# Gated cross-attention with a routed feed-forward: the row buffer's fill, the first loads and two small transposes are placed elsewhere

### What does this kernel compute?

```python
# x: (16, 100, 512)   ctx: (16, 722, 512)   16 heads of 32, mask all zero or -1e9
q = layernorm(x) @ Wq.T + bq;  k = ctx @ Wk.T + bk;  v = ctx @ Wv.T + bv
attn = softmax(q @ k.T / sqrt(32) + mask)            # per batch and head
x = x + tanh(g_xattn) * ((attn @ v) @ Wo.T + bo)
h = layernorm(x)
gates = softmax(h @ gate_w + gate_b)                 # 8 experts, top 2 of each token
# each token's two experts: gelu(gelu(h w1 + b1) w2 + b2) w3 + b3, weighted by the gates
x = x + tanh(g_ffn) * sum_of_two(gate * expert(h))
```

### What was edited?

Each of the eight fills of the row buffer waits for a count of scores (1, 7, 13, ... 43; a batch makes 32). The first loads change their order, Wk and Wv come in halves, and each half is split by itself. The gates' tanh runs first. Keys of the first context half begin on half of the weights' rows. The waits for small tensors are separate ones. The next weights wq and wo, the mask and the second context are loaded in another order. In the body, the transposes of x2 and of xn stand behind the heads' last transpose of their group, and the key unit ahead of it is halved. The reciprocal is taken of 4 columns, then spread by a copy.

```diff
             for e in range(E):
+                pool.wait_ge(scored, 6 * e + 1)
                 pool.dma_start(xs_dram[e * REGION:(e + 1) * REGION, :].rearrange("(t p) d -> p t d", p=P),
...
-            sp.dma_start(x_ln[:], x[0]).then_inc(xln_loaded, 16)
-
-            sp.dma_start(wo_sb[:], wk.rearrange("(t p) n -> p t n", p=P)).then_inc(raw_loaded[0], 16)
-            load_ctx(0, 0)
+            def load_weights(dst, src, loaded):
+                for k in range(2):
+                    rows = slice(k * D // 2, (k + 1) * D // 2)
+                    sp.dma_start(dst[:, 2 * k:2 * k + 2, :],
+                                 src[rows, :].rearrange("(t p) n -> p t n", p=P)).then_inc(loaded[k], 16)
+
             sp.dma_start(gates_raw[:, 0:1], spread(g_x, P)).then_inc(gates_loaded, 16)
             sp.dma_start(gates_raw[:, 1:2], spread(g_f, P)).then_inc(gates_loaded, 16)
+            load_weights(wo_sb, wk, raw_loaded[0])
+            load_ctx(0, 0)
             sp.dma_start(bk_sb[:], bk).then_inc(bk_loaded, 16)
-            sp.dma_start(wq_sb[:], wv.rearrange("(t p) n -> p t n", p=P)).then_inc(raw_loaded[1], 16)
+            load_weights(wq_sb, wv, raw_loaded[1])
             load_ctx(0, 1)
-            sp.dma_start(bv_sb[:], spread(bv, TT)).then_inc(small_loaded, 16)
-            sp.dma_start(bq_sb[:], bq).then_inc(small_loaded, 16)
+            sp.dma_start(bv_sb[:], spread(bv, TT)).then_inc(bv_loaded, 16)
+            sp.dma_start(x_ln[:], x[0]).then_inc(xln_loaded, 16)
+            sp.dma_start(bq_sb[:], bq).then_inc(bq_loaded, 16)
+            sp.wait_ge(ctx_lo, 2)
+            load_ctx(1, 0)
+            sp.wait_ge(w_lo, 4)
+            sp.dma_start(wq_sb[:], wq.rearrange("(t p) n -> p t n", p=P)).then_inc(wq_loaded, 16)
+            sp.dma_start(mask_sb[:], mask[0]).then_inc(mask_loaded, 16)
+            sp.dma_start(wo_sb[:], wo.rearrange("(t p) n -> p t n", p=P)).then_inc(wo_loaded, 16)
+            sp.wait_ge(ctx_lo, 4)
+            load_ctx(1, 1)
+            sp.dma_start(x_res[:], x[0]).then_inc(xres_loaded, 16)
             sp.dma_start(gw_sb[:], gw.rearrange("(t p) n -> p t n", p=P)).then_inc(small_loaded, 16)
...
                 transpose_probs(b, 5)
                 if n is not None:
-                    keys(b, n, 3, 0)
+                    keys(b, n, 3, 0, FRONT)
                 transpose_probs(b, 6)
+                if n is not None:
+                    keys(b, n, 3, 0, BACK)
+                transpose_probs(b, 7)
                 if t is not None:
                     transpose_x2(b, t)
-                transpose_probs(b, 7)
...
                 transpose_probs(b, 9)
                 if n is not None:
-                    keys(b, n, 2, 1)
+                    keys(b, n, 2, 1, FRONT)
                 transpose_probs(b, 10)
                 if n is not None:
+                    keys(b, n, 2, 1, BACK)
+                transpose_probs(b, 11)
+                if n is not None:
                     transpose_xn(b, n)
-                transpose_probs(b, 11)
...
             pe.wait_ge(w_lo, 1)
-            for m in range(DT):
-                keys(PRO, 0, m, 0)
+            pe.wait_ge(ctx_lo, 1)
+            keys(PRO, 0, 0, 0, FRONT)
+            keys(PRO, 0, 1, 0, FRONT)
             pe.wait_ge(w_lo, 2)
+            pe.wait_ge(ctx_lo, 2)
+            keys(PRO, 0, 0, 0, BACK)
+            keys(PRO, 0, 1, 0, BACK)
+            keys(PRO, 0, 2, 0)
+            keys(PRO, 0, 3, 0)
+            pe.wait_ge(w_lo, 4)
...
-            pe.wait_ge(wq_wo_loaded, 32)
+            pe.wait_ge(wq_loaded, 16)
             queries(PRO)
-            pe.wait_ge(small_loaded, 16 * 5)
...
+                copy_probs(b, 6)
                 if n is not None:
                     keys_high(b, 1 - odd, 3, 0)
-                copy_probs(b, 6)
+                copy_probs(b, 7)
                 if t is not None:
                     copy_transposed(b, "X2T", x2t)
-                copy_probs(b, 7)
...
-                nc.vector.reciprocal(recip_sum[:],
-                                     exp_sum[:, at].rearrange("s (h a) -> s h a", a=1).broadcast_to([S, HQ, HD])).then_inc(recip_ready, 1)
+                nc.vector.reciprocal(recip[:], exp_sum[:, at]).then_inc(recip_made, 1)
+                dve.wait_ge(recip_made, DT * b + g + 1)
+                nc.vector.tensor_copy(recip_sum[:], recip[:].rearrange("s (h a) -> s h a", a=1).broadcast_to([S, HQ, HD])
+                                      ).then_inc(recip_ready, 1)
```

More of the change, by code:

```diff
@@ L140, in attention @@
     bk_loaded = sem("bk_loaded")
+    bv_loaded = sem("bv_loaded")
+    bq_loaded = sem("bq_loaded")
     small_loaded = sem("small_loaded")
     gates_loaded = sem("gates_loaded")
-    raw_loaded = [sem("wk_loaded"), sem("wv_loaded")]
-    wq_wo_loaded = sem("wq_wo_loaded")
+    raw_loaded = [[sem(f"{w}_loaded_{k}") for k in range(2)] for w in ("wk", "wv")]
+    wq_loaded = sem("wq_loaded")
+    wo_loaded = sem("wo_loaded")
     w_hi = sem("w_hi")
@@ L176, in attention @@
     pt_copied = sem("pt_copied")
+    recip_made = sem("recip_made")
     recip_ready = sem("recip_ready")
@@ L223, in attention @@
         exp_sum = sb(mem, "exp_sum", [S, H])
+        recip = sb(mem, "recip", [S, HQ])
         recip_sum = sb(mem, "recip_sum", [S, HQ, HD])
@@ L360, in _ @@
             sp.dma_start(bo_sb[:], spread(bo, S)).then_inc(small_loaded, 16)
[L361 to L369, removed]
             sp.wait_ge(xn_ready, 1)
@@ L417, in keys @@
             def keys(body, n, m, half, cs=range(DT)):
-                if m == 0:
+                if m == 0 and (half == 1 or n > 0):
                     pe.wait_ge(ctx_lo, 4 * n + 2 * half + 2)
@@ L497, in project_o @@
                     after_unit(body, "A3")
+                    pe.wait_ge(wo_loaded, 16)
                 for c in cs:
@@ L513, in router_logits @@
                 bank, ready = bank_for(body, "LG")
+                pe.wait_ge(small_loaded, 16 * 3)
                 after_unit(body, "X2T")
@@ L770, in body @@
                 exps(b, 11)
+                copy_probs(b, 10)
                 if n is not None:
                     keys_high(b, 1 - odd, 2, 1)
-                copy_probs(b, 10)
+                copy_probs(b, 11)
                 if n is not None:
                     copy_transposed(b, "XT", xt)
-                copy_probs(b, 11)
                 if after is not None:
@@ L794, in body, with weights_high @@
                 copy_probs(b, 15)
-            def weights_high(k):
-                act.wait_ge(raw_loaded[k], 16)
-                nc.scalar.activation((wk_hl, wv_hl)[k][0][:], (wo_sb, wq_sb)[k][:], ACT.Copy).then_inc(w_hi, 1)
+            def weights_high(w, k):
+                act.wait_ge(raw_loaded[w][k], 16)
+                at = slice(2 * k, 2 * k + 2)
+                nc.scalar.activation((wk_hl, wv_hl)[w][0][:, at, :], (wo_sb, wq_sb)[w][:, at, :], ACT.Copy).then_inc(w_hi, 1)
+            act.wait_ge(gates_loaded, 32)
+            nc.scalar.activation(gate_x[:], gates_raw[:, 0:1], ACT.Tanh).then_inc(gates_ready, 1)
+            nc.scalar.activation(gate_f[:], gates_raw[:, 1:2], ACT.Tanh).then_inc(gates_ready, 1)
             nc.scalar.preload_act_table_set("natural_log_exp_and_others")
-            weights_high(0)
+            weights_high(0, 0)
             ctx_high(0, 0)
+            weights_high(0, 1)
             ctx_high(0, 1)
-            weights_high(1)
             act.wait_ge(pads_zero, PADS)
             act.wait_ge(bk_loaded, 16)
-            rstd_start(0, 0)
+            weights_high(1, 0)
+            weights_high(1, 1)
             keys_high(PRO, 0, 0, 0)
+            keys_high(PRO, 0, 1, 0)
             ctx_high(0, 2)
-            keys_high(PRO, 0, 1, 0)
             ctx_high(0, 3)
@@ L813, in _ @@
             keys_high(PRO, 0, 3, 0)
+            rstd_start(0, 0)
             for m in range(DT):
@@ L821, in _ @@
             copy_transposed(PRO, "XT", xt)
[L822 to L825, removed]
             queries_high(0)
@@ L1142, in body, with weights_low @@
                 recips(b, 3)
[L1144 to L1147, removed]
+            def weights_low(w, k):
+                dve.wait_ge(w_hi, 2 * w + k + 1)
+                hi, lo = (wk_hl, wv_hl)[w]
+                at = slice(2 * k, 2 * k + 2)
+                nc.vector.tensor_tensor(lo[:, at, :], (wo_sb, wq_sb)[w][:, at, :], hi[:, at, :].bitcast(F32),
+                                        ALU.subtract).then_inc(w_lo, 1)
             nc.vector.memset(bank_rows[96:TT, 4:6, 0:3 * S], 0.0).then_inc(pt_zero, 1)
-            weights_low(0)
+            weights_low(0, 0)
             ctx_low(0, 0)
+            weights_low(0, 1)
             ctx_low(0, 1)
-            norm_in(0)
-            weights_low(1)
             dve.wait_ge(bk_loaded, 16)
+            weights_low(1, 0)
+            weights_low(1, 1)
             keys_low(PRO, 0, 0, 0, 0)
+            keys_low(PRO, 0, 0, 1, 0)
             ctx_low(0, 2)
-            keys_low(PRO, 0, 0, 1, 0)
```

(7 more changed lines are left out.)

### Where does the old version spend its time?

The page is one execution under the profiler, slowest core; times in us unless marked ns, Lnnn a source line. Parts: engine busy times, 40 slices in busy tenths (PEclk is TensorE's granted clock), DMA queues, the critical chain, the costliest instruction groups (busy, mean ns, idle before and its releaser), DMA issues. The chain is left out here.

```text
span 1952.9 us, 40258 instructions
## 1 busy us (share of the span) xinstructions
PE 1828.0 (94%) x15680; PEld 1596.4 (82%) x15680; DVE 1091.6 (56%) x2825; ACT 918.9 (47%) x1728; POOL 172.5 (9%) x195
## 2 busy tenths in 40 slices
PE   5599999999999999999998649999999999999997
PEld 5587888788888888888886448888999999999997
DVE  3266666666666666666764320000677777776773
ACT  2255555555555555555654311222555555554552
POOL 2000000000000000000000001011111111111211
PEclk9799999999999999999998669999999999999999
DMA  9921112111211121112100069996576666667772
GB/s 358 388 69 29 54 36 59 29 55 35 59 30 54 35 59 35 49 35 59 43 10 24 14 233 399 359 342 234 178 217 210 209 210 210 209 215 215 210 209 49
DMA packets 110394, 269.73 MB, mean 138 GB/s; under 512 B 14484, under 2 KB 30868, under 8 KB 110257
## 3 DMA queue, kind: packets, MB, share of 16 engines
q1 hardware_dynamic: 95792, 225.46, 34.6%
q0 software_dynamic: 14464, 42.35, 7.8%
HBM read 221.10 MB, written 46.66 MB: 137 GB/s over the span
## 5 line engine op out<-in xcount | busy, mean ns | idle before, releaser
L696 ACT ACTIVATE probs<-probs,neg_max 100x722 f32<-100x722 f32 x256 | 227.6, 890 | 91.3 <-DVE neg_max L920 91.3
L913 DVE CUSTOM_DVE_ANT_0 probs<-bank_rows,mask_sb 100x361 f32<-100x361 f32 x512 | 240.5, 526 | 49.4 <-PE bank_rows L467 46.4
L1690 DVE TENSOR_TENSOR w_low<-stage,w_high 128x1024 fp32r<-128x1024 f32 x192 | 233.2, 1225 | 48.0 <-ACT w_high L1622 47.2
L477 PEld LDWEIGHTS bank_rows<-ident,probs 100*120 100x120 f32 (+1 forms) x1536 | 171.5, 161 | 69.3 <-issue 44.6
L477 PE MATMUL bank_rows<-ident,probs 100*120 100x100 f32 (+1 forms) x1536 | 193.4, 264 | 31.1 <-ACT p_t L701 25.2
L701 ACT ACTIVATE p_t<-bank_rows 121x600 f32<-121x600 f32 x256 | 171.9, 672 | 104.2 <-PE bank_rows L477 101.4
L1527 PE MATMUL bank_rows<-h_high,w_low 128*128 128x256 f32 x768 | 217.4, 283 | 0.0
L1527 PE MATMUL bank_rows<-h_high,w_high 128*128 128x256 f32 x768 | 217.4, 283 | 0.0
L1527 PE MATMUL bank_rows<-h_low,w_high 128*128 128x256 f32 x768 | 217.4, 283 | 0.0
L1622 ACT ACTIVATE w_high<-stage 128x1024 fp32r<-128x1024 f32 x192 | 199.9, 1055 | 29.4 <-DMA stage<-in_L_ffn_w 29.3
L425 PE MATMUL bank_rows<-ctx_t_high,wk_high 128*128 128x360 f32 (+1 forms) x512 | 182.3, 356 | 31.6 <-DVE k_low L885 18.4
(11 more groups left out here) (191 smaller groups left out, 3599.2 us busy)
## 6 DMA issues: line engine op xcount, KB each, us to landing
stage<-in_L_ffn_w SPq DMA_DIRECT2D x192, 512.0 KB, 4.1
plain_w<-in_L_ffn_w SPq DMA_DIRECT2D x16, 2048.0 KB, 15.4
plain_w<-in_L_ffn_w SPq DMA_DIRECT2D x8, 4096.0 KB, 17.1
expert_in_rows<-filling POOLq DMA_DIRECT2D x8, 3341.0 KB, 55.3
ctx_raw<-in_ctx SPq DMA_DIRECT2D x16, 724.0 KB, 5.5
ctx_raw<-in_ctx SPq DMA_DIRECT2D x16, 720.0 KB, 4.9
xs_sb<-expert_in_rows SPq DMA_DIRECT2D x12, 514.0 KB, 4.9
b_sb<-in_L_ffn_b SPq DMA_DIRECT2D x20, 256.0 KB
```

The lines of the kernel that those rows point to most:

```text
L477: last = nc.tensor.transpose(pt_bank[i // 3][0:rows, i % 3 * S:(i % 3 + 1) * S], probs[:, h % HQ, off:off + rows], ident[0:S, 0:S])
L696: nc.scalar.activation(p, p, ACT.Exp, bias=neg_max[:, h:h + 1], scale=-1.0, accum_out=exp_sum[:, h:h + 1]).then_inc(probs_ready, 1)
L913: nc.vector.tensor_tensor_reduce(out=probs[:, q, at], in0=score_bank[q][0:S, 0:HALF], in1=mask_sb[:, at], scale=-1.0, scalar=BIG, op0=ALU. ...
L1690: nc.vector.tensor_tensor(lo, src, hi.bitcast(F32), ALU.subtract).then_inc(chunk_lo[which], 1)
```

### What were the times without the change?

| what | us |
|---|---|
| median of 3 runs | 1955.44 (1953.3 to 1957.66) |
| profiled execution, its time / its span | 1954.64 / 1952.9 |
| TensorE busy (matmul), whole span | 1828.0 (94%) |
| TensorE busy, 0 to 100 us | 59.2 |
| TensorE's waits, 0 to 110 us: for split context, k_low, v, q_low | 13.1, 18.4, 5.8, 1.9 |
| TensorE busy, 250 to 850 us | 589.76 of 600 |
| a context half from issue to landing, median of the whole run (two sizes) | 5.5, 4.9 |
| granted clock in 20:40, 40:60, 60:80, 80:100 | 0.88, 0.76, 0.77, 0.91 |

### What was predicted before the run?

The prediction took data loads to bound the first 84 us and TensorE later. Its terms: 1955.4 - 33 (opening) - 10 (batches) - 1 (reciprocal) + 3 (fill beside first batches) = 1914 us, range 1903 to 1929.

### Did it help?

Run time went down by 2.4%.

The kernel takes 1909.76 us (median of 4 runs, 1907.38 to 1910.18) against 1956.55 us before (4 runs, 1953.3 to 1958.73): a ratio of 0.976, 95% interval 0.9743 to 0.9777. The span of the profiled execution is 1908.0 us, 44.9 us less than before.

A forecast was written before the change was run, and what follows sets the result against it.

The forecast's parts named there:

- The opening, forecast 33 us: Opening up to the split of the first queries: moves from 83 to about 50 us, 33 us less.
- where 12 were allowed: TensorE's opening waits, 39.2 us: 10 us of first loads and splits and 2 us from queries to scores remain.
- where 6 had been forecast: Opening: matmuls at the lower granted clock between 20 and 100 us give back about 6 us.
- The cause given for it: Opening: eight fill transfers take all the bandwidth the loads want; the change lets the fill begin only when scores exist.
- The batches, forecast 10 us: Steady stretch, 15 batches: half a key unit between heads replaces transposes' copy waits, about 1 us a batch, 10 us counted.
- The fill beside batches 0 and 1, charged 3 us: First two batches: 26.7 MB in some 75 us nearly fills the DMA engines; batch 1's late mask may delay scores, 3 us.
- the feared way to a slower kernel: Batches 1 to 3: loads queue behind the fill, 25 us late twice, clock drops; about 1962 us, chance of slower 0.04.
- The reciprocal, forecast 1 us: Cheaper reciprocal shortens VectorE, off the path; the scores' wait for it is only 3.3 us, 1 us counted.

### Why the prediction came near, and where it missed

The forecast was 1914 us with a range of 1903 to 1929; the kernel takes 1909.76 us. Two things make the 46.8 us, and neither is the reciprocal. The opening, up to VectorE's split of the first queries just ahead of the first scores, fell from 83.20 to 53.26 us: after its first 11.3 us TensorE hardly waits there any more for loads, which had come late beside the bulk fill of the row buffer. With the fill delayed and nothing else changed the opening took 55.06 us and the kernel 1926.42 us. The 14 later batches that still prepare a next one fell from 64.12 to 63.04 us each, since half a key unit (half a block of the next batch's key matmuls) now stands between two heads' transposes and hides the copy of the head before. With the small transposes put back between the heads and the key units whole again, the batch took 64.23 us and the kernel 1927.11 us.

That the sum came within 4 us of the measured time is in part luck: the opening was put 3.1 us too high and the batches 5.0 us too low.

**The opening, forecast 33 us, measured 29.9 us.** The forecast put the end of the opening at about 50 us, as the long waits go and TensorE's own work is left, and that is how it went. TensorE's waits there fell from 39.2 us to 11.3 + 2.0 + 0.4 + 0.4 = 14.1 us, where 12 were allowed: 25.1 us for 27. That leaves 29.9 - 25.1 = 4.8 us to the clock, where 6 had been forecast, and TensorE's busy time up to that split agrees: 44.65 us before and 39.84 us after for the same number of matmuls, 204. The granted clock from 20 to 40 us was 1.00, before 0.88, and from 40 to 60 us 0.91, before 0.76.

**The cause given for it was only half of it.** This is the step that missed. The forecast said that the fills take all the bandwidth that the loads want, and that letting the fill begin with the scores is what frees them. The fill did not take all: from 7 to 55 us before, its queue's packets took 68.1% of the engines and the loads' queue 32.9%, by the profile. The Trainium skill's page "DMA: Bandwidth & Descriptors", section "Queues, rings and completion order", says that a DMA engine goes round between the queues that have work, and takes each queue's own descriptors in order. The trace agrees as far as both queues moved at once; it shows no order of single descriptors. What the runs show is that it matters which load stands ahead of which. With the fill started at once beside the new loads (their new order, the weights in halves, the separate waits) the queries were split at 53.38 us, as early as with the paced fill; with the fill paced and the loads as before, at 55.06 us. Each is enough by itself. Before, ScalarE waited 17.7 us for the second batch's context, whose first half stood behind Wq, Wo and the mask and took 37.4 us to land: in the new order, with the fill at once, it took 19.5 us and was there in time. TensorE waited 16.7 us behind that context and 5.3 us behind a common wait for five small loads, which the change also splits. So by the trace most of the gain without pacing is the order's, but the order alone was not run.

**What pacing gains beside the new loads is one wait.** With the fill at once and all else changed the kernel took 1926.89 us, 17.1 us more, and VectorE stood 17.40 us ahead of batch 0 for the output bias. Batch 0 doesn't use that bias. With this wait moved to its use in batch 1 and the fill still at once, the kernel took 1908.52 us. So the paced fill and the late wait are two ways to the same time.

**The batches, forecast 10 us, measured 15.0 us.** The mechanism was right and the term too small. TensorE's waits for the copy of the head before, 0.51 us twice a batch, were read from the trace, and a third of them was kept back because some might return at the next scores. None did: TensorE was busy 599.34 of 600 us. With the key units whole and the small transposes behind both heads, so with nothing between them, the wait grew to 0.85 us and the kernel took 1938.13 us, 28.4 us more. It is the work between two heads that counts, not the place of the small transposes.

**The fill beside batches 0 and 1, charged 3 us: no load came late.** The DMA engines' share was 0.89 to 1.00 from 60 to 150 us, as forecast, and batch 0 took 57.4 us against 57.2 before. That is no clean price of the fill, as before it still ran beside the first part of batch 0 (share 1.00 from 80 to 100 us, granted clock 0.91). Batches 1 to 3 took (299.79 - 110.64) / 3 = 63.05 us each, like the later ones. VectorE, which adds the mask, waited for no load from 50 to 320 us. So the feared way to a slower kernel, loads of the first batches late by 25 us, didn't come about. What batch 0 may have lost is told under the clock at the end.

**The reciprocal, forecast 1 us, shows no gain.** With the one of 128 columns (0.94 us) put back for that of 4 columns and its copy (0.17 and 0.23 us) a later batch took 63.03 us, no more than with the short one, and the kernel 1911.69 us. The intervals of the two ratios to the kernel before overlap (0.9765 to 0.9797, and 0.9743 to 0.9777), so a gain of 1 us in the whole can't be told from none.

### To carry to other kernels

When a bulk transfer shares the DMA engines with first loads, look at which load each engine's next instruction waits for and in what order the queue holds them, before the bulk is delayed; here the delay alone, or the new loads without the delay, gave nearly the same opening (55.06 and 53.38 us, with both 53.26). A wait for a group of loads placed ahead of a loop makes all of them urgent: put it where the data is used. Where an engine alternates with another over one buffer, place its own independent work between two uses until the wait for the other's copy is gone. Here, for a copy of 0.67 us, the wait was 0.85 us with nothing between, 0.51 us with 0.51 us of small transposes, and 0 with half a key unit, about 1.1 us; the least that is enough wasn't measured.

### What was not expected?

- The instruction that issues a load can itself be held up. With the fill under way the issue of 16 KB took 10.76 us and that of 3.1 KB 7.20 us; with the paced fill the same two took 0.37 and 0.44 us. In the kernel before, the issue of the second batch's two context halves took 17.70 us in all. A load late in the list was so late twice, at its issue and on its way.
- A small dip of the clock is left open. From 55 to 60 and from 65 to 70 us the granted clock of the changed kernel was 0.71 and 0.68, and batch 0 took 57.4 us. With the fill at once and the wait moved it was 1.00 there, and batch 0 took 54.2 us. An estimate from the two 5 us windows, 5 x 0.29 + 5 x 0.32 = 3.1 us, is about that difference. TensorE waited about 2.0 us for the split queries at 53 us in both. All four other runs with the paced fill dipped as well (0.67 to 0.79 in their lowest 5 us window between 55 and 70 us, batch 0 of 56.2 to 58.8 us), and only one run without pacing can be compared. Whether the pacing lets the clock drop, and how, wasn't tried.
